# 32x64 score products in four banks, halved transposes, roots by logarithm, and a norm moved to GpSimd

**Profiler page.** How to read it: one execution, slowest core, us unless ns; L and a number is a source line. 1 busy time by engine, 2 the same in 40 slices (tenths; PEclk the granted TensorE clock), 3 DMA queues, 4 the chain that set the end, 5 groups by cost and what they waited for, 6 DMA issues and landing times.

```text
span 1101.6 us, 31005 instructions
## 1 busy us (share of the span) xinstructions
PE 906.0 (82%) x10154; PEld 709.1 (64%) x10154; DVE 740.0 (67%) x1936; ACT 721.2 (65%) x1796; POOL 565.9 (51%) x786
## 2 busy tenths in 40 slices
PE   3999989899996389999648888995899999879804
PEld 2777767677765169999625666664677777847601
DVE  4688888777776946666469888777622222857795
ACT  2677778788873547777538888975455554458725
POOL 6455645566663045555378888640333333038615
PEclk9999999899997589999959999997899999889955
DMA  5000050000002012222211000430000000511002
GB/s 140 14 15 17 14 152 12 2 2 0 0 1 77 0 39 67 65 65 65 49 41 25 25 23 25 134 104 1 1 0 0 0 0 16 138 44 38 18 0 77
DMA packets 53188, 41.44 MB, mean 38 GB/s; under 512 B 11176, under 2 KB 45716, under 8 KB 53124
## 3 DMA queue, kind: packets, MB, share of 16 engines
q1 hardware_dynamic: 48220, 31.50, 10.2%
q0 software_dynamic: 4320, 8.86, 3.2%
q10 hardware_dynamic: 584, 0.26, 0.1%
HBM read 27.42 MB, written 9.24 MB: 33 GB/s over the span
## 4 chain that ended last, share of the span: by engine, by line
PE 55%; DVE 18%; issue 8%; POOLq 7%; ACT 4%; POOL 3%; SPq 2%; another core or an unknown queue 1%; DMA 1%; DVEq 0%; ACTq 0%
PE ps_s L1179 14%; PE ps_o L1179 12%; PE ps_xa L1179 7%; PE ps_t L1277 6%; PE ps_v L1179 6%; POOLq L808 5%; PE ps_t L1179 5%; POOL work L809 2%; DVE work L1671 2%; DVE rowmax L1668 2%; PE ps_v L1297 2%; POOLq L798 1%; DVE stats L1612 1%; SPq L540 1%
## 5 line engine op out<-in xcount | busy, mean ns | idle before, releaser
L742 POOL TENSOR_TENSOR shared<-kts,kmask 128x512 f32<-128x512 f32 x192 | 242.4, 1284 | 154.5 <-ACT qts L911 69.5
L1668 DVE TENSOR_REDUCE rowmax<-ps_s 128x16 f32<-128x1024 f32 x96 | 117.4, 1223 | 54.6 <-PE ps_s L1179 54.6
L770 POOL DMA_INDIRECT xg<-x_rows,row_from x71 | 76.6, 1079 | 113.4 <-PE ps_xa L1359 62.9
L940 ACT COPY probs_t<-ps_t 128x1024 f32<-128x1024 f32 x96 | 97.3, 1013 | 45.6 <-PE ps_t L1277 44.1
L1671 DVE TENSOR_TENSOR work<-ps_s,rowmax 128x1024 f32<-128x1024 f32 x96 | 117.6, 1225 | 3.3
L1179 PE MATMUL ps_s<-shared,qts 64*64 64x512 f32 (+1 forms) x896 | 117.9, 589 | 1.1 <-POOL qts L824 1.1
L1179 PE MATMUL ps_o<-shared,probs_t 128*64 128x18 f32 x3072 | 108.2, 213 | 6.0 <-ACT probs_t L940 5.5
L1179 PEld LDWEIGHTS ps_o<-shared,probs_t 128*64 128x64 f32 x3072 | 98.9, 139 | 12.7 <-ACT probs_t L940 8.6
L932 ACT ACTIVATE work<-work 128x1024 f32<-128x1024 f32 x96 | 101.9, 1062 | 5.5 <-DVE work L1671 3.9
L1277 PE MATMUL ps_t<-ident,work 128*128 128x128 f32 x768 | 100.6, 274 | 0.8 <-ACT work L932 0.6
L809 POOL COPY work<-h_all 128x64 f32 x152 | 39.3, 261 | 109.2 <-issue 107.9
(11 more groups left out here) (368 smaller groups left out, 2245.8 us busy)
## 6 DMA issues: line engine op xcount, KB each, us to landing
y_rows<-work SPq DMA_DIRECT2D x71, 64.0 KB
w<-in_L_ffn_e_w_dram SPq DMA_DIRECT2D x2, 2048.0 KB, 10.9
w<-rhs_const SPq DMA_DIRECT2D x2, 1536.0 KB, 11.0
x_res<-in_x_dram SPq DMA_DIRECT2D x4, 512.0 KB, 6.6
ctx_in<-in_ctx_dram SPq DMA_DIRECT2D x32, 64.0 KB, 1.8
x_rows<-h_all SPq DMA_DIRECT2D x1, 2048.0 KB, 9.9
ctx_dup<-in_ctx_dram SPq DMA_DIRECT2D x32, 64.0 KB, 1.8
out_dram<-x_res SPq DMA_DIRECT2D x16, 128.0 KB, 1.9
```

The lines of the kernel that those rows point to most:

```text
L742: i = pool.tensor_tensor(km[:, par, g, :, :], kts[:, par, g:g + 1, :].to_broadcast([P, 8, SEQ]), kmask[:, :, :], ALU.mult)
L770: pool.indirect_dma_start(xg[:, t % XBUFS, :], None, x_d, bass.IndirectOffsetOnAxis(row_from[:, t:t + 1], 0)).then_inc(xg_loaded[t % XBUFS ...
L940: nc.scalar.copy(probs_t[:, par, :], ps_t[:, :]).then_inc(S["pts_ready"], 1)
L1668: V.tensor_reduce(rowmax[:, par, :], s3, AXX, ALU.max).then_inc(S["max_ready"], 1)
```

**Old kernel.**

| | us |
|---|---|
| median of 3 runs | 1096.73 (1093.76 to 1100.88) |
| the profiled execution | 1103.51 |
| its span in the trace | 1101.6 |
| PE busy | 906.0 (82%) |
| PE weight loads busy | 709.1 (64%) |
| DVE (VectorE) busy | 740.0 (67%) |
| ACT (ScalarE) busy | 721.2 (65%) |
| POOL (GpSimd) busy | 565.9 (51%) |

**Task.**

```python
for l in range(L):
    x = x + _attn(_ln(x, ln1_w[l], ln1_b[l]), wq[l], wk[l], wv[l], wo[l], bq[l], bk[l], bv[l], bo[l])
    h = _ln(x, ln2_w[l], ln2_b[l])
    moe = _token_moe if l % 2 == 0 else _seq_moe
    x = x + moe(h, gate_w[l], gate_b[l], e_w1[l], e_b1[l], e_w2[l], e_b2[l])
# _attn, per head:
att = jnp.einsum('bhqd,bhkd->bhqk', q, k) * hd ** (-0.5)
att = jnp.where(causal, att, -jnp.inf)
att = jax.nn.softmax(att, axis=-1)
y = jnp.einsum('bhqk,bhkd->bhqd', att, v).transpose(0, 2, 1, 3).reshape(Bb, T, C)
# _ln: (x - m) / jnp.sqrt(v + 1e-05) * w + b
```

**Patch.** The scores of a tile are made by eight products, four blocks of 32 feature rows (four heads each) by two sequences, with 256 moving columns each; each block of 32 rows has a bank of its own, so that scores take the four banks that scores and transposed probabilities shared before. The mask is laid down in two passes, with a padded identity and a second mask operand, since a block of 32 rows holds half of the 64 key positions. Keys with zeros are half as wide. Exponential, transposes and their evacuation are done in two halves of 512 columns, the transposes through one bank, and the transposed output and its projection move to the rest of the bank of the weighting. VectorE's maximum and subtraction become two steps with the norm and the residual addition between them. The square root with a reciprocal becomes a logarithm with an exponential, and ScalarE's function tables are loaded at set places. The norm that fills `inner` in the first self-attention and the norm ahead of the second self-attention move from ScalarE to GpSimd.

```diff
-KM_HEADS = 8
+KM_HEADS = 4
+ROWGROUPS = HEADS // KM_HEADS
...
-        kbd = shared[:, B_END:K_END].rearrange("p (b a n) -> p b a n", b=2, a=8)
+        kbd = shared[:, B_END:KM_END].rearrange("p (b a n) -> p b a n", b=2, a=KM_HEADS)
...
-        identb = sb("identb", [P, P], BF16)
+        ident_pad = sb("ident_pad", [P, 32 + P + 32], BF16)
+        identb = ident_pad[:, 32:32 + P]
...
-        kmask = sb("kmask", [P, 8, SEQ])
+        kmask = sb("kmask", [P, KM_HEADS, SEQ])
         kmask4 = sb("kmask4", [P, 4, SEQ])
         causal = sb("causal", [P, 8, SEQ], BF16)
+        causal_o = sb("causal_o", [P, KM_HEADS, SEQ], BF16)
...
-        ps_s = psum("ps_s", 1024)
-        ps_t = psum("ps_t", 1024)
+        ps_st = psum("ps_st", 2048)
+        ps_s, ps_t = ps_st[:, 0:1024], ps_st[:, 1024:2048]
+        ps_h = ps_st[:, :].rearrange("p (r n) -> p r n", r=ROWGROUPS)
+        ps_h4 = ps_h[:, :, 0:KM_HEADS * SEQ].rearrange("p r (h k) -> p r h k", h=KM_HEADS)
...
+                fresh(pool.memset(causal_o[:, :, :], 0.0))
+                for r in range(ROWGROUPS):
+                    part = causal_o[r * 32:(r + 1) * 32, :, :]
+                    select(part, [[0, KM_HEADS], [-1, SEQ]], 32 * ((r + 1) % 2), 1, ALU.is_ge, NEG)
...
                     for g in range(SPT):
                         i = pool.tensor_tensor(km[:, par, g, :, :],
-                                               kts[:, par, g:g + 1, :].to_broadcast([P, 8, SEQ]),
+                                               kts[:, par, g:g + 1, :].to_broadcast([P, KM_HEADS, SEQ]),
                                                kmask[:, :, :], ALU.mult)
                     i.then_inc(S["kbd_ready"], 1)
                 return fn
-            def bias_step(t, par):
+            def inner_step(t, par):
+                at = tile(inner, t)
+                pool.tensor_tensor(at, tile(x_res, t), rstd[:, bass.ds(t, 1)].to_broadcast([P, D]), ALU.mult
+                                   ).then_inc(S["inner_scaled"], 1)
+                pool.wait_ge(S["inner_scaled"], t + 1)
+                pool.sem_inc(S["pool_begun"], 1)
+                pool.tensor_tensor(at, at, nbias[:, bass.ds(t, 1)].to_broadcast([P, D]), ALU.add
+                                   ).then_inc(S["inner_ready"], 1)
                 pool.wait_ge(S["inner_ready"], t + 1)
-                pool.tensor_tensor(tile(inner, t), tile(inner, t), obias[:, 0, :], ALU.add
-                                   ).then_inc(S["bias_added"], 1)
+                pool.sem_inc(S["pool_begun"], 1)
+                pool.tensor_tensor(at, at, obias[:, 0, :], ALU.add).then_inc(S["bias_added"], 1)
+            def normalise(t, par):
+                pool.wait_ge(S["rstd_ready"], CH_SELF1 + t // GROUP + 1)
+                seen(pool, S["xt_ready"], TB[1] + t - 1)
+                pool.tensor_scalar(xn[:, par, :], tile(inner, t), aggr[:, t, 0:1], rstd[:, t:t + 1],
+                                   ALU.subtract, ALU.mult).then_inc(S["xn_ready"], 1)
...
-            chained(pool, [[(2, kbd_step(ATT["x"])), None], [(2, kbd_step(ATT[0])), (4, bias_step)]])
+            chained(pool, [[(2, kbd_step(ATT["x"])), None], [(2, kbd_step(ATT[0])), (4, inner_step)]])
...
-            straight([(AHEAD, kbd_after_scores), (AHEAD - 1, four_biases), (0, fetch)])
+            straight([(LEAD, normalise), (AHEAD, kbd_after_scores), (AHEAD - 1, four_biases), (0, fetch)])
...
+            nc.scalar.preload_act_table_set("natural_log_exp_and_others")
...
-                    nc.scalar.activation(probs[:, par, :], shifted[:, par, :], ACT.Exp, scale=HD ** -0.5
-                                         ).then_inc(S["probs_ready"], 1)
+                    for half in range(2):
+                        part = slice(512 * half, 512 * half + 512)
+                        nc.scalar.activation(probs[:, par, part], shifted[:, par, part], ACT.Exp, scale=HD ** -0.5
+                                             ).then_inc(S["probs_ready"], 1)
                 return fn
-            def evac_pt(base):
+            def evac_pt(base, half):
                 def fn(t, par):
-                    act.wait_ge(S["pt_ready"], ATT[base] + t + 1)
-                    nc.scalar.copy(probs_t[:, par, :], ps_t[:, :]).then_inc(S["pts_ready"], 1)
+                    act.wait_ge(S["pt_ready"], 2 * ATT[base] + 2 * t + 1 + half)
+                    nc.scalar.copy(probs_t[:, par, 512 * half:512 * half + 512], ps_v[:, :]).then_inc(S["pts_ready"], 1)
                 return fn
...
-            def inner_step(t, par):
-                nc.scalar.activation(tile(inner, t), tile(x_res, t), ACT.Identity, bias=nbias[:, bass.ds(t, 1)],
-                                     scale=rstd[:, bass.ds(t, 1)]).then_inc(S["inner_ready"], 1)
             def attention(base, l):
-                return [(L_OUT, evac_yt(base)), (L_WEIGH, evac_pt(base)), (2, evac_qk(base, l)),
-                        (L_SCORES, exp_step(base)), (1, evac_t(base, l, None if l is None else 0, l is None)),
-                        (2, evac_v(base), VBUFS), (3, inner_step) if l == 0 else None]
+                return [(L_OUT, evac_yt(base)), (L_WEIGH, evac_pt(base, 0)), (2, evac_qk(base, l)),
+                        (L_WEIGH, evac_pt(base, 1)), (1, evac_t(base, l, None if l is None else 0, l is None)),
+                        (2, evac_v(base), VBUFS), (L_SCORES, exp_step(base))]
...
+            roots = [0]
+            def inverse_root(dst, tmp, src, **scaled):
+                roots[0] += 1
+                nc.scalar.activation(tmp, src, ACT.Ln, **scaled).then_inc(S["log_ready"], 1)
+                act.wait_ge(S["log_ready"], roots[0])
+                return nc.scalar.activation(dst, tmp, ACT.Exp, scale=-0.5)
+            def row_root(k, a=0, b=NT, twice=False):
                 act.wait_ge(S["vare_ready"], k + 1 - (NGROUP if k >= CH_PRE1 else 0))
                 n_ = 2 if twice else 1
-                nc.scalar.activation(stds[:, 0:n_, a:b], vares[:, 0:n_, a:b], ACT.Sqrt).then_inc(S["std_ready"], 1)
-            row_std(CH_CROSS)
+                inverse_root(rstds[:, 0:n_, a:b], logs[:, 0:n_, a:b], vares[:, 0:n_, a:b]).then_inc(S["rstd_ready"], 1)
+            row_root(CH_CROSS)
...
+            nc.scalar.preload_act_table_set("gelu_and_others")
...
-            def normalise(t, par):
-                if t % GROUP == 0:
-                    act.wait_ge(S["nbias_ready"], 2 + t // GROUP + 1)
-                seen(act, S["xt_ready"], TB[1] + t - 1)
-                nc.scalar.activation(xn[:, par, :], tile(inner, t), ACT.Identity, bias=nbias[:, t:t + 1],
-                                     scale=rstd[:, t:t + 1]).then_inc(S["xn_ready"], 1)
+            nc.scalar.preload_act_table_set("natural_log_exp_and_others")
             def group_root(t, par):
                 if t % GROUP == 0:
                     act.wait_ge(S["stats_done"], t + GROUP)
-                    nc.scalar.activation(stds[:, 0, t:t + GROUP], aggr[:, t:t + GROUP, 1], ACT.Sqrt, bias=eps_col[:, :]
-                                         ).then_inc(S["std_ready"], 1)
-            straight([(0, group_root)] + [step for step in attention(1, 1) if step] + [(0, normalise)])
+                    inverse_root(rstd[:, t:t + GROUP], logs[:, 0, t:t + GROUP], aggr[:, t:t + GROUP, 1], bias=eps_col[:, :]
+                                 ).then_inc(S["rstd_ready"], 1)
+            straight([(0, group_root)] + attention(1, 1))
...
-                    for s in range(SPT if masked else 0):
-                        for r in range(2):
-                            h_ = slice(64 * r, 64 * r + 64)
-                            mm(ps_s3[64 * s:64 * s + 64, r, :], identb[h_, h_],
-                               causal[h_, :, :].rearrange("p a b -> p (a b)"), True, False)
+                    for half in range(2 if masked else 0):
+                        for s in range(SPT):
+                            for r in range(ROWGROUPS):
+                                rows_, c = slice(32 * r, 32 * r + 32), 32 + 32 * r - 32 * half
+                                mm(ps_h[64 * s:64 * s + 64, r, 0:KM_HEADS * SEQ], ident_pad[rows_, c:c + SEQ],
+                                   (causal[rows_, 0:KM_HEADS, :] if half == r % 2 else causal_o[rows_, :, :])
+                                   .rearrange("p a b -> p (a b)"), half == 0, False)
                     for s in range(SPT):
-                        for r in range(2):
-                            h_ = slice(64 * r, 64 * r + 64)
-                            i = mm(ps_s3[64 * s:64 * s + 64, r, :], qts[h_, par, s * SEQ:(s + 1) * SEQ],
-                                   km[h_, par, s, :, :].rearrange("p h k -> p (h k)"), not masked, True)
+                        for r in range(ROWGROUPS):
+                            rows_ = slice(32 * r, 32 * r + 32)
+                            i = mm(ps_h[64 * s:64 * s + 64, r, 0:KM_HEADS * SEQ], qts[rows_, par, s * SEQ:(s + 1) * SEQ],
```

(99 more changed lines are left out.)

9 lines of the change are left out of this document (4 added, 5 removed).

**Predicted.** It took TensorE to bound the first self-attention, VectorE's load to limit the cross attention, and VectorE's busy time as the second self-attention's floor. Savings 6 + 8 + 15 + 7 = 36 us gave about 1061 us, range 1036 to 1083.

**After the run.** New time over old: 0.9718, so faster.

The changed kernel takes 1067.18 us in the median of 4 runs (1065.51 to 1075.05), the kernel before 1098.81 us (1093.76 to 1107.52, 4 runs). The ratio is 0.9718, with a 95% interval of 0.9638 to 0.9799: 31.6 us faster. The profiled executions differ by 38.0 us of span (1101.6 and 1063.6).

A forecast was written before the change was run, and what follows sets the result against it.

The forecast's parts named there:

- First self-attention: TensorE is full; masks and scores fall from 1.20 to about 1.0 us, 0.2 us saved per tile, 6 us in all.
- Cross attention: No masks, 16 small products: TensorE could save 0.4 us, but VectorE already works 110.20 of 130 us; 8 us counted.
- Second self-attention: GpSimd's halved keys save 1.3 us a tile, the norm adds some 0.5; ScalarE loses norm and table loads; 15 us gained.
- The floor: In the second self-attention, VectorE's 137.07 busy us are the floor, reached at about 150 us.
- Elsewhere: Table loads leave the chains of norms, routing and head norms; 7 us counted.
- The way to the slower side: 32-row blocks not side by side: scores and masks some 2 us a tile, kernel about 1115 us; chance of slower 0.05.
- VectorE's new order of steps: In the second self-attention, the reordered VectorE hides its waits; no size of its own given.

**Why the prediction was right, and where a term was off.**

The main cause of the outcome is the narrow score blocks with their halved keys: with these put back to 64 rows and full width, and the norm on ScalarE in both cases, the kernel took 1090.7 instead of 1060.6 us. The roots by logarithm are the second cause: with the old ones put back into the changed kernel it took 1091.8 instead of 1067.2 us. The two are not independent: the roots alone, on the kernel before, brought only 7.9 us, since there GpSimd's key work of 2.5 us a tile holds the second self-attention next. Step by step from the kernel before (1097.4 us beside these runs): it takes 1089.5 with the new roots, 1090.7 with the halved transposes, the new order of steps and the first norm on GpSimd as well, 1060.6 with the narrow blocks, and 1067.2 with the second norm moved to GpSimd too; the last two overlap in their intervals.

The prediction said 1061 us with a range of 1036 to 1083, from 36 us saved; 31.6 us were measured. Term by term:

- **First self-attention, 6 us forecast, 13.5 us in the traces.** It said that TensorE bounds this stage (it is the whole chain of waits, before and after) and that masks and scores fall from 1.20 to 1.0 us, as 32 products at 33 ns each, a price taken from the weighting products. This is the mis-sized term, and its way of pricing is what failed: masks and scores took 0.79 us, and the number of products does not set it. Eight products start within 0.02 us of each other. Sixteen mask products of 256 columns took the same 0.24 us as four of 512 columns, and the scores alone fell, from 1.03 to 0.61 us. The weighting became 0.11 us a tile shorter as well, but not by the narrow blocks, as it is as short with 64-row blocks (0.94 us); its cause is open. And 0.23 us a tile were given back, which the prediction did not count, because the transposes now pass through one bank in two pieces. Net: 4.55 to 4.25 us a tile, some 9 us over the stage. The other 4 us lie in a few tiles near the stage's start. The granted clock was at its lower level there, 1.2 GHz, for 7.0 us in the execution before and for 3.5 us in the changed one. Table loads explain little of it: the old roots put back cost 1.2 us in this stage, and the new roots alone on the kernel before brought nothing in it (148.9 against 148.7 us).
- **Cross attention, 8 us forecast, 6.5 us in the traces, and the reason was only half right.** It named VectorE's load as the limit to 0.4 us saved a tile. VectorE was busy for 61.5 of 70 us after the change, but in the kernel before TensorE was the whole chain of waits. Scores fell from 1.02 to 0.69 us, and a tile from 4.38 to 4.24, some 4 us over the stage; the rest lies in the first tiles, which vary. The halved transposes took 0.06 us of the gain: with them and 64-row blocks a tile took 4.44 us. The way over VectorE's division of the last tile (0.66 us), for which TensorE's next transpose waits, and a first piece of transposes of 0.50 instead of 0.44 us took about 0.1 more.
- **Second self-attention, 15 us forecast, 14.3 us in the traces; the size was met with terms that were not.** The forecast let GpSimd's turn fall by 0.8 us a tile, 1.3 saved by the halved keys and 0.5 added by the norm, until VectorE's busy time holds the stage at about 150 us. The keys saved 1.09 us (2 x 0.737 instead of 2 x 1.284), the norm cost 0.81, so 0.28 us were left of 0.8. GpSimd's keys were still rightly named: with only the key work made wide again this stage took 25.4 us more, 6.14 instead of 5.01 us a tile. The forecast also took the norm's move for relief of ScalarE; with the norm put back on ScalarE the stage took 150.5 instead of 151.6 us, so the move brought nothing here. The floor came near in time but not in kind: VectorE was busy for 68.1 of 80 us, and what takes 5.0 us a tile is a loop in which VectorE and TensorE wait for each other, beside GpSimd's turn of the same length. The new roots alone, on the kernel before, made this stage 9.1 us shorter; the narrow blocks, with the norm on ScalarE, 8.1 us. Table loads cost more than a sum of busy time says: with the old roots back in the changed kernel the stage took 11.7 us more, with ScalarE at 68.2 of 80 us.
- **Elsewhere, 7 us forecast, 3.3 us in the traces** (0.7 in the expert stage, 2.6 behind). The steps where table loads left the chain did shrink, by 2.6 us ahead of the recurrent layer and by 2.4 us between it and the int8 product; the sequence experts took 3.5 us more in this execution (149.2 instead of 145.7 us), which they also do in some executions of kernels that do not touch them.
- **The way to the slower side** was that blocks of 32 rows would not run side by side, so that masks and scores take some 2 us. They do run side by side: 0.79 us with masks, 0.69 without. The Trainium skill, "TensorEngine Tiling (Array Packing)", section "Key Properties", says that different tiles can execute weight loads and products in parallel; the timeline bears it out for eight of 32 x 64, whose products start within 0.02 us.
- **VectorE's new order of steps**, which the prediction expected to hide its waits, was never put back alone. Together with the halved transposes and the first norm on GpSimd it brought nothing beside the roots (1090.7 against 1089.5 us); what it does with narrow blocks is not shown.

The errors of size went both ways, +7.5, -1.5, -0.7 and -3.7 us. That the sum of 36 us came so near the profiled pair (38.0 us) and the medians (31.6 us apart) is in part luck: the largest error, in the first self-attention, made up for the others.

**What to carry to other kernels.**

Price a step by what bounds its own products. Here eight small products side by side cost the columns of one, so splitting a product into more and narrower ones made the masks no dearer and the scores 0.4 us cheaper. Then ask what the change adds beside it: halving the transposes gave 0.23 us a tile back in the first self-attention and 0.14 in the cross attention. When one engine's work is moved to another, add it to that engine's turn first; here GpSimd could take the norm's 0.81 us only because its key work had fallen by 1.1. With wide keys the same move cost 21.4 us (1112.1 against 1090.7 us). And a function-table load costs latency to whatever comes next in ScalarE's order, even where ScalarE is not full (68.2 of 80 us busy with the loads in).

**What the runs showed of the hardware.**

- VectorE's combination of expert rows reads two operands from SBUF. In the kernel before with the new roots it took 0.34 us where it started just as GpSimd's key product ended, and 0.8 to 2.4 us where that product ran; its median was 0.82 us, and most of the long ones ended 0.16 us after the product did. With half-width keys the median was 0.34 us. The Trainium skill, "GPSIMD Engine Reference", section "1. Specifications", says that SBUF interfaces are shared with VectorE, with contention for instructions of two SBUF inputs; the trace agrees.
- On GpSimd the norm as one scalar instruction (128x128, two scalars per row) took 0.81 us, while an operation on a 128x128 operand and a broadcast column took 0.40 us in the first self-attention: doing the norm in two such operations costs the same.
- Each table load took 1.283 us in every place. The Trainium skill, "ScalarE: Activation LUTs", section "What ACT_TABLE_LOAD costs", has the same figure, with a drain of about 1.38 us beside it that does not show here: with the old roots back, ScalarE's step before a load ended 0.02 us ahead of it and the next one began 0.01 us behind it. The section "Table sets: the hidden batching unit" says that logarithm and exponential share one set; the loads between root and exponential are indeed gone from the changed kernel's trace.
- Halving a ScalarE instruction of 1024 columns costs 0.16 us for a copy (2 x 0.586 against 1.013 us) and 0.18 us for an exponential (2 x 0.622 against 1.062).
- Small products on separate blocks of TensorE start together: eight products of 32 x 64 with 256 columns started within 0.02 us, and sixteen mask products (two sets) took 0.24 us, as much as four of 64 x 64 with 512 columns.
